# Two stages of a Sinkhorn and LSTM kernel written as one program, with parts of the loop and of the weight loading moved

## The diff under test

1. Both stages stand in one block, so the meeting of the engines and the clearing of the semaphores between them are gone. The clearing is done by SyncE at step 0 of the second pass.
2. The bias is one load of 8 KB per partition, not four of 512-byte pieces, and is issued behind the weights. Four weight chunks are issued once batch 0 of the last `form_w` is done, before `x`, the others behind `x`.
3. ScalarE rounds weight chunks 0 and 2 while the loop ends.
4. In the loop `add_w(0)` moves from slot 7 to slot 6 of the twelve slots of `form_w(1)`, `add_dif` from slot 6 to slot 9, and `add_w(1)` from slot 7 to slot 4 of `form_kv(0)`. `decide` follows `form_v(0)` on VectorE.
5. GpSimd forms the difference `u_dif` before it keeps the old `u`; the last `u` is kept by VectorE.
6. In every second chunk of the preparation VectorE empties three of the six banks, not two.

```diff
-    EVAC_BY_DVE = (1, 4)
+    EVAC_BY_DVE = ((1, 4), (1, 3, 5))
 ...
-            with nc.Block() as block:              # end of the first program
-                @block.sync
-                def _(sp):
-                    for done in solved_with:
-                        sp.sem_clear(done)
 ...
+                            if s == 0:             # second pass, SyncE
+                                for done in solved_with:
+                                    sp.sem_clear(done)
 ...
-                    for b in range(B):
-                        sp.wait_ge(w_done[b], ITERS + 1)
-                    for j in range(2):
-                        sp.dma_start(x_step[:, j, :], x_v[:, j, :]).then_inc(x_in[j], 16)
-                    for k in range(KC + HB):
-                        w = wx_v[k] if k < KC else wh_v[k - KC]
-                        sp.dma_start(w_raw[:, k, :], w).then_inc(w_in[k], 16)
+                        sp.wait_ge(w_done[0], ITERS + 1)
+                        for k in range(KC):
+                            load_w(k)
+                        sp.wait_ge(w_done[1], ITERS + 1)
+                        for j in range(2):
+                            sp.dma_start(x_step[:, j, :], x_v[:, j, :]).then_inc(x_in[j], 16)
+                        for k in range(KC, KC + HB):
+                            load_w(k)
+                        sp.dma_start(bias_row[:], bias.partition_broadcast(P)).then_inc(bias_in, 16)
+                        sp.wait_ge(kv_done[1], ITERS + 1)
 ...
-                    for g in range(4):
-                        sp.dma_start(bias_row[:, :, g, :], bias[g * H:(g + 1) * H].rearrange("(b j) -> b j", b=HB)
-                                     .partition_broadcast(P)).then_inc(bias_in, 16)
 ...
-                    for k in range(0, KC, 2):      # ScalarE
-                        round_w(k)
+                        round_w(0)
+                        act.wait_ge(v_spread, 1)
+                        nc.scalar.copy(v_row[:], p_v[:, :]).then_inc(v_copied, 1)
+                        round_w(2)
+                        act.wait_ge(kv_done[1], ITERS + 1)
 ...
                     def iteration(it, par):        # VectorE
                         add_parts(w_sums, 0, 0, it, w_done, w_turned, w_summed)
-                        decide(it, par)
                         form_v(it, 0)
+                        decide(it, par)
                         add_parts(w_sums, 1, 1, it, w_done, w_turned, w_summed)
 ...
                     def iteration(it, par):        # TensorE
                         form_w(it, par, 0, {})
-                        form_w(it, par, 1, {6: lambda: add_dif(it), 7: lambda: add_w(it, 0)})
-                        form_kv(it, 0, {7: lambda: add_w(it, 1)})
+                        form_w(it, par, 1, {6: lambda: add_w(it, 0), 9: lambda: add_dif(it)})
+                        form_kv(it, 0, {4: lambda: add_w(it, 1)})
                         form_kv(it, 1, {})
 ...
-                            keep_u(it - 1, 1 - par)   # GpSimd
-                            iteration(it, par)
-                    keep_u(ITERS, 0)
+                                iteration(it, par, lambda: keep_u(it - 1, 1 - par))   # called behind u_dif
 ...
+                        dve.scalar_tensor_tensor(out=u_of(kept), in0=u_parts[1][:, 0, :, :], scalar=active[:, 0:1],
+                                                 in1=u_of(faded), op0=ALU.mult, op1=ALU.add).then_inc(kept_ready, 1)
```

More of the change, by code:

```diff
@@ L91, in sinkhorn_lstm, with sem @@
         v_wide = sb("v_wide", [P, KC, B, CH], F32)
-        w_in = [ctx.enter_context(nc.semaphore(f"w_in{k}")) for k in range(KC + HB)]
-        x_in = [ctx.enter_context(nc.semaphore(f"x_step_in{j}")) for j in range(2)]
-        e_in = [ctx.enter_context(nc.semaphore(f"e_step_in{j}")) for j in range(2)]
+        bias_row = sb("bias_row", [P, G4], F32)
+        def sem(name, stack=ctx):
+            return stack.enter_context(nc.semaphore(name))
+        chunk_in = [sem(f"chunk_in{k}") for k in range(KC + HB)]
+        x_in = [sem(f"x_step_in{j}") for j in range(2)]
+        e_in = [sem(f"e_step_in{j}") for j in range(2)]
+        bias_in = sem("bias_in")
         z = pb("z", [P, 4, 512])
@@ L102, in sinkhorn_lstm @@
         with ExitStack() as mem:
[L103 to L112, removed]
+            sb("k_part_home", [P, B * S * PARTS * M // 2 - (KC + HB) * G4 - 4 * M - G4], F32, mem)
             turned = sb("turned", [P, NC, LC * PARTS * KC * P], BF16, mem)
@@ L158, in sinkhorn_lstm @@
             ring = [bank[:, :].bitcast(BF16) for bank in (p_a, p_b, p_s, p_v)]
-            small = (p_a, p_b)
-            w_cols = [bank[:, 0:KC] for bank in small]
+            small_banks = (p_a, p_b)
+            w_cols = [bank[:, 0:KC] for bank in small_banks]
             dif_all = p_s[:, 0:B]
@@ L164, in sinkhorn_lstm, with solved, each @@
             row_u = p_s[:, 64:64 + L]
[L166 to L182, removed]
+        with ExitStack() as early:
+            solved_with = []
+            def solved(name):
+                solved_with.append(sem(name, early))
+                return solved_with[-1]
+            def each(name, count=B):
+                return [solved(f"{name}{n}") for n in range(count)]
+            small_in = solved("small_in")
+            zeroed = solved("zeroed")
+            ident_ready = solved("ident_ready")
+            exp_ready = solved("exp_ready")
+            first_ready = solved("first_ready")
+            rest_ready = solved("rest_ready")
+            second_ready = solved("second_ready")
+            third_ready = solved("third_ready")
+            bank_turned = solved("bank_turned")
+            kept_by_act = solved("kept_by_act")
+            kept_by_dve = solved("kept_by_dve")
+            summed = solved("summed")
+            totalled = solved("totalled")
+            scaled = solved("scaled")
+            c_turned_ready = solved("c_turned_ready")
+            prepared = solved("prepared")
             w_done = each("w_done")
@@ new lines, in next_e @@
+                        def next_e(s):
+                            j = s % 2
+                            sp.wait_ge(x1_ready, s - 1)
+                            sp.dma_start(e_step[:, j, :], e_dram[s]).then_inc(e_in[j], 16)
+                        keep_x1(0)
+                        next_e(2)
+                        next_x(2)
+                        keep_x1(1)
+                        next_e(3)
+                        for s in range(L):
+                            if s + 3 < L:
+                                next_x(s + 3)
+                            if s + 2 < L:
+                                keep_x1(s + 2)
+                            if s + 4 < L:
+                                next_e(s + 4)
+                            if s >= L - 2:
+                                j = s % 2
+                                sp.wait_ge(first.x1_out[j], 8 * L)
+                                sp.wait_ge(first.x_turned, s + 1)
+                                load_x1(second, j, j)
+                            first_stores(s)
+                            if s >= L - 2:
+                                sp.wait_ge(first.g_out[j], 16)
+                                load_g(second, g_dram, j, j)
+                                if s == L - 1:
+                                    shift_cell(second, first, L)
+                                sp.wait_ge(first.gates_ready, 4 * s + 4)
+                                sp.wait_ge(first.z_out[j], 8 * L)
+                                load_z(second, z_dram, j, j)
@@ new lines, in _ @@
+                        for s in range(L):
+                            j, n = s % 2, s // 2
+                            if s + 2 < L:
+                                sp.wait_ge(second.x_turned, s + 1)
+                                load_x1(second, s + 2, j)
+                            sp.wait_ge(second.g_summed, s + 1)
+                            if s == 0:
+                                for done in solved_with:
+                                    sp.sem_clear(done)
+                            sp.dma_start(g_dram[s], flat(g_new, j)).then_inc(second.g_out[j], 16)
+                            if s + 2 < L:
+                                sp.wait_ge(first.g_out[j], 16 * (n + 2))
+                                load_g(second, g_dram, s + 2, j)
+                            else:
+                                sp.wait_ge(second.g_out[j], 16)
+                                load_g(third, g_dram, j, j)
+                            sp.wait_ge(second.pre_ready, 4 * s + 4)
+                            sp.dma_start(z_dram[s], z_buffer(j)).then_inc(second.z_out[j], 16)
+                            if s == L - 1:
+                                shift_cell(third, second, L)
+                            sp.wait_ge(second.gates_ready, 4 * s + 4)
+                            sp.wait_ge(second.z_out[j], 16 * (n + 1))
+                            if s + 2 < L:
```

(156 more changed lines are left out.)

2132 lines of the change are left out of this document (963 added, 1169 removed).

## The program it belongs to

```python
def _sinkhorn(M, r, c):
    K = jnp.exp(-M / MU); K = K / jnp.maximum(K.sum(axis=(-2, -1), keepdims=True), EPS)
    def step(carry, _):
        u, u_prev, v = carry
        active = jnp.max(jnp.sqrt(jnp.sum((u - u_prev) ** 2, axis=-1))) > TOL
        v_new = c_ / jnp.maximum(jnp.einsum('bnm,bnk->bmk', K, u), EPS)
        u_new = r_ / jnp.maximum(jnp.einsum('bnm,bmk->bnk', K, v_new), EPS)
        ...                      # where(active, new, old) for u, v and u_prev
    (u, _, v), _ = jax.lax.scan(step, (u0, u_prev0, v0), None, length=ITERS + 1)   # ITERS = 30
    return u * K * jnp.swapaxes(v, -2, -1)

def lstm(x, h0, Wx, Wh, b):
    xz = jnp.einsum('ntd,dk->ntk', x, Wx) + b
    def step(carry, xz_t):
        z = xz_t + prev_h @ Wh
        ...                      # sigmoid gates i, f, o and tanh g
        return (next_h, next_c), next_h

x = x + _sinkhorn(x, r, c)
x = x + lstm(x, c, Wx, Wh, b)
```

## Where the time went without the edit

| What | Value |
|---|---|
| time, median of 3 | 1630.71 us |
| profiled execution | 1629.71 us, span 1627.9 us |
| TensorE busy | 1480.1 us (91%) |
| VectorE, ScalarE, GpSimd busy | 1029.7, 613.3, 250.3 us |
| Sinkhorn loop, 100 to 300 us | TensorE busy 100%, VectorE 67%, ScalarE 9% |
| 20 to 65 us (preparation), of 45 us | VectorE busy 41.4, ScalarE 41.5 us |
| emptying one ring bank there | ScalarE 1.01 us, VectorE 0.69 us |
| 410 to 420 and 420 to 430 us | DMA share 1.01 and 1.04, at 424 and 381 GB/s; TensorE busy 1.92 and 6.74 us of 10 |
| last work of the first program, first of the second | 411.07 us, 416.48 us |

### Profiler output for the unedited kernel

How to read it: one execution, slowest core, us unless ns; L and a number is a source line. 1 busy time by engine, 2 the same in 40 slices (tenths; PEclk the granted TensorE clock), 3 DMA queues, 4 the chain that set the end, 5 groups by cost and what they waited for, 6 DMA issues and landing times.

```text
span 1627.9 us, 33615 instructions
## 1 busy us (share of the span) xinstructions
PE 1480.1 (91%) x11973; PEld 1023.8 (63%) x11973; DVE 1029.7 (63%) x2530; ACT 613.3 (38%) x1689; POOL 250.3 (15%) x376
## 2 busy tenths in 40 slices
PE   3699999999499999989999999999999999888886
PEld 3544444444377676767888888887676776655554
DVE  7766666666466677665555555565676767655555
ACT  7710111101354454442323333233454545444443
POOL 0011111111112232230101010011111111111111
PEclk9899999999799999999999999999999999999999
DMA  5011111112877766656666666667889896556563
GB/s 220 21 42 50 52 52 51 40 52 75 313 269 253 266 243 258 251 194 245 244 241 235 242 243 251 239 240 257 290 300 296 290 300 213 193 205 221 212 207 128
DMA packets 93872, 325.23 MB, mean 200 GB/s; under 512 B 10510, under 2 KB 12566, under 8 KB 68240
## 3 DMA queue, kind: packets, MB, share of 16 engines
q1 hardware_dynamic: 93840, 324.85, 56.4%
HBM read 183.52 MB, written 140.51 MB: 199 GB/s over the span
## 4 chain that ended last, share of the span: by engine, by line
PE 54%; DVE 10%; DMA 5%; issue 3%; ACT 2%; SPq 1%; DVEq 0%; ACTq 0%
PE z L1423 24%; PE z L1413 7%; PE z L1414 7%; PE z L1419 7%; PE z L1408 4%; DMA e_step<-e_scratch 3%; DVE ht L1161 2%; PE p_b L1402 2%; DVE gates L1142 2%; DVE gates L1144 2%; PE p_s L1402 2%; DVE z_old L1126 1%; PE p_a L1396 1%; DVE z_old L1119 1%; DVE h L1154 1%
## 5 line engine op out<-in xcount | busy, mean ns | idle before, releaser
L1423 PE MATMUL z<-weights,ht 128*128 128x512 f32 x1904 | 504.4, 406 | 39.3 <-DVE ht L1161 31.3
L1423 PEld LDWEIGHTS z<-weights,ht 128*128 128x128 f32 x1904 | 340.9, 189 | 147.4 <-DVE ht L1161 59.2
L999 ACT ACTIVATE gates<-z_old 128x384 f32<-128x384 f32 x304 | 156.5, 515 | 315.0 <-DVE z_old L1126 257.8
L1126 DVE TENSOR_TENSOR z_old<-z,z_old 128x512 f32<-128x512 f32 x176 | 112.4, 684 | 174.9 <-PE z L1423 174.9
L1413 PE MATMUL z<-lows,xt_hi 128*128 128x512 f32 x512 | 209.4, 409 | 0.0
L1414 PE MATMUL z<-weights,xt_lo 128*128 128x512 f32 x512 | 201.4, 393 | 0.0
L534 PE MATMUL z<-k_part,u_parts 128*3 128x512 bf16 x2976 | 169.5, 379 | 2.0 <-ACT turned L333 2.0
L546 PE MATMUL z<-turned,v_parts 128*3 128x512 bf16 x2976 | 169.2, 379 | 0.0
L939 POOL TENSOR_TENSOR g_new<-g_old,ht 128x512 f32<-128x512 f32 x54 | 70.1, 1298 | 505.4 <-PE z L1423 505.4
L1004 ACT ACTIVATE gates<-cell 128x256 f32<-128x256 f32 x240 | 99.9, 416 | 121.4 <-DVE cell L1149 121.4
L1408 PE MATMUL z<-weights,xt_hi 128*128 128x512 f32 x496 | 119.3, 393 | 11.5 <-DVE z_old L1119 11.5
(11 more groups left out here) (144 smaller groups left out, 1840.0 us busy)
## 6 DMA issues: line engine op xcount, KB each, us to landing
z_old<-z_scratch SPq DMA_DIRECT2D x88, 1024.0 KB, 4.8
z_scratch<-z_old SPq DMA_DIRECT2D x64, 1024.0 KB, 4.6
z_scratch<-w_raw SPq DMA_DIRECT2D x24, 1024.0 KB, 11.0
g_old<-g_scratch SPq DMA_DIRECT2D x88, 256.0 KB, 3.1
x_step<-x_scratch SPq DMA_DIRECT2D x64, 256.0 KB, 4.9
g_scratch<-g_new SPq DMA_DIRECT2D x56, 256.0 KB, 2.0
turned<-in_x_dram SPq DMA_DIRECT2D x8, 1024.0 KB, 12.0
e_step<-in_x_dram SPq DMA_DIRECT2D x32, 256.0 KB, 2.8
```

The lines of the kernel that those rows point to most:

```text
L999: nc.scalar.activation(gates[:, b, 0:3, :], opened[:, 0:3, :], ACT.Sigmoid)
L1126: dve.tensor_tensor(z_old[:, j, b, :, :], bank(b), z_old[:, j, b, :, :], ALU.add).then_inc(ph.pre_ready, 1)
L1423: last = pe.matmul(z[:, b, :], ht[:, j, k, :], columns(wh_hi, k, b), start=(starts and k == 0), stop=(k == HB - 1))
```

## Forecast, written ahead of the run

In the loop it took TensorE's matmul stream plus small waits as the bound; between the stages, the full DMA queue. 6 less 1.5 less 0.5 gave 4 us slower, 1634.7 us; it predicted 1634.5 us, range 1625 to 1641.

## On the chip

The kernel needs nearly the same time, 0.4% more.

The changed kernel takes 1636.94 us, median of 13 runs, and the kernel before 1630.71 us, median of 13. The ratio is 1.004, 95% interval 1.003 to 1.0049: slower by 5 to 8 us. The profiled execution of the changed kernel took 1639.77 us, 2.8 us above its median.

A forecast was written before the change was run, and what follows sets the result against it.

The forecast's parts named there:

- Loop: 31 iterations of the loop: add_w(1) in slot 4 makes TensorE stand about 0.4 us; net 0.2 us per iteration, 6 us slower.
- the 0.2 us: Ahead of form_kv(0): TensorE time lost per iteration waiting for v, which moving decide behind form_v(0) gives back, about 0.2 us.
- From the loop to the LSTM: Between the stages: the full DMA queue ends last, and only the small pieces of the bias are saved, about 1.5 us.
- the 5.4 us in which the engines met: Between the stages: the engines meet for 5.4 us, but that is not what ends last.
- the saved pieces of the bias: DMA queue between the stages: bytes stay the same, and only the bias's small pieces are saved, about 1.5 us.
- Preparation: Before the loop: half a bank per chunk passed from ScalarE to VectorE gains at most the last chunk, about 0.5 us.
- Clearing semaphores in the second pass: Second pass: the clearing should hide; no time was put on it in the sum.

## Review

### Why the prediction was right, and which of its terms were not

The prediction was 4 us slower, added up as 6 us lost in the loop, 1.5 us gained on the way to the LSTM, 0.5 us gained in the preparation, and nothing for the clearing of the semaphores. Measured was 6.2 us slower, a ratio of 1.004 (1.003 to 1.0049). The main cause is the one it named: **the small sum `add_w(1)` was moved from slot 7 to slot 4 of `form_kv(0)`, ahead of the moment at which its operand exists, and TensorE stands there in each of 31 iterations.** With that slot alone changed in the kernel before, the loop took 336.03 us and not 330.52 us (the changed kernel: 336.07 us), and the time was 1.0044 (1.0027 to 1.006) of the kernel before. With that slot alone put back in the changed kernel the loop took 325.29 us and the time was 0.9972 (0.9962 to 0.9981) of the kernel before: the other changes of the loop are a gain of 5.2 us, which the slot turned into a loss.

- **Loop, predicted 6 us slower: right.** The step was: transpose and reduce of w end 1.0 us after `form_kv(0)` begins, slot 4 is reached at about 0.9 us, and 0.2 us earlier once `decide` no longer delays v, so TensorE waits some 0.4 us of which 0.2 us are given back. Measured: +5.55 us, or 0.17 us per iteration (10.75 to 10.92 us). With slot 7 in the changed kernel an iteration takes 10.58 us, 0.17 us less than before, and slot 4 then adds 0.34 us. (Of the 28 matmuls in 1.69 us from which the 0.9 us were worked out, 16 are 0.97 us; in the changed kernel they took 1.05 us.) The wait uses up what was given back, as the sum had it: in the kernel before, slot 4 alone makes the iteration just as long, 10.92 us. The profile shows the wait as weight loading that is idle for 0.70 us until the reduce on VectorE ends; TensorE's own row gives only 0.19 us for it, since the ends of its matmuls are modelled. The Trainium skill (TensorE: Matmul & The Clock Gate, The mechanism) says that matmuls start and end strictly in program order; by that rule the matmuls behind the waiting sum, which had their operands, could not pass it, and the trace agrees: the next ones began at 302.08, behind the sum at 302.00.
- **Its reason for the 0.2 us was mostly another one.** The prediction gave them to the new place of `decide` behind `form_v(0)`. In the traces the v of batch 0 comes 0.31 us sooner behind the transpose of its w, and 0.27 us of that lie ahead of the small sum `add_w(0)`, which moved one slot forward and ahead of `add_dif`, a move that the prediction did not price; from that sum to v, where `decide` stood in the way, only 0.04 us are gained. The two moves were not run apart.
- **From the loop to the LSTM, predicted 1.5 us faster.** The step was: the 5.4 us in which the engines met are not on the path, because the store of x1 stands behind the weights in the one DMA queue. Measured: 1.15 us faster to the first `add_bias`, and 2.1 to 3.3 us in three other traces with the same order of loads. The reason was right: without the meeting the store of x1 went out 7.1 us sooner behind the loop, and the load that waits for it only 1.5 us sooner; with 4 MB of weights issued behind that store and not ahead of it, that load went out 2.3 us after the store and not 12.3 us, and the first `add_bias` came 10 us sooner behind the loop. It gave no time, since the gates then waited for the weights themselves (31.1 us behind the loop, 30.0 us in the changed kernel). That the saved pieces of the bias make the gain, as the prediction had it, is not shown: no run changed the bias alone. The Trainium skill (DMA: Bandwidth & Descriptors, Queues, rings and completion order) says that each DMA engine consumes the descriptors of a ring in order; the 12.3 and 2.3 us agree with it.
- **Preparation, predicted 0.5 us faster: the step that failed.** The prediction saw both engines nearly full, and yet counted only what ScalarE is spared and put the copies that VectorE takes over at nothing. Measured: the loop began 2.64 us later, and with two banks for VectorE in every chunk it began at 77.25 us again, 2.6 us sooner. From the second split to the last VectorE had been busy 41.9 of 45.5 us; with the third bank it was busy 43.6 of 47.0 us, while ScalarE fell from 42.1 to 40.6 us. A bank takes VectorE 0.69 us, and four more of them 2.8 us, which is about the loss: VectorE's idle time in that stretch stayed at 3.4 to 3.6 us, since it stands in its program order (1.27 us ahead of the third bank of one odd chunk) with the next split behind it, so added work was added time. Both engines were 92% busy, and a bank moved from one to the other cost its length on the second.
- **Clearing semaphores in the second pass, predicted to hide: not borne out, and not settled.** In the trace SyncE issued the first store of that pass 3.8 us later, and TensorE waited for x 3.3 us over the pass, where it had waited 0.5 us. Over all traces the second pass took 370.1 to 372.4 us with the clearing in it (five kernels) and 368.6 and 369.1 us with it between the stages (two). With the clearing spread over ten steps the time was 1.0047 (1.003 to 1.0064) of the kernel before, no better than with all of it at once. No kernel of one program was run without the clearing, so that it is the cause stays open.

The loop (+5.5 us) and the preparation (+2.6 us) were measured by changing them alone; the way to the first `add_bias` (-1.15 to -3.3 us) and the second pass (+1.0 to +3.7 us) are read from traces of one execution each. Together they allow 6 to 11 us, and the interval of the measured ratio is 5 to 8 us. The sign was forecast from the loop, and rightly. That the total lies within 2.2 us of the forecast is in part luck: the preparation came out 3.1 us worse than forecast and the second pass was put at nothing, while the loop came out 0.5 us better and the way to the LSTM, in three of four traces, up to 1.8 us better.

### What to carry to other kernels

Before a dependent small matmul is moved forward in a stream of large ones, count from the trace when its operand is there and when the stream reaches the slot: here slot 7 cost nothing that shows and slot 4 stopped TensorE once per iteration, 10.8 us over the loop. Before a barrier is taken away, look at what lands last behind it; here it was a DMA queue that stayed full through the meeting of the engines (DMA share 1.01 from 410 to 420 us), and with the meeting of 5.4 us gone, and the loads reordered, the stretch became 1.15 to 3.3 us shorter. When two engines share a job and both are over 90% busy, price the moved piece on the engine that receives it, in its program order: four copies of 0.69 us came out as 2.6 us.

### What was not expected

- One slot number swings the loop by 10.8 us of 336 us (325.29 us with slot 7, 336.07 us with slot 4), from a gain of 0.28% to a loss of 0.4% of the whole time.
- Getting the first `add_bias` 10 us nearer to the loop by reordering loads brought no earlier gates: 31.1 us behind the loop and not 30.0 us.
- The small sum `add_w(0)`, moved one slot forward almost in passing, brings v 0.27 us sooner, and the new place of `decide` at most 0.04 us.
- In the second pass a late load of x lengthens single steps: 13.7 and 13.2 us among steps of 11.9 us.
